# Running six expert tiles of a routed FFN during the routing of the last tokens

### Which function is being tuned?

```python
def gnn(x, adj, W1, b1, W3, b3, Wf, bf):           # x 2048 x 256, adj 2048 x 2048
    h = relu(adj @ (x @ W1) + b1)
    h = relu(adj @ (h @ W3) + b3)
    return tanh(h @ Wf + bf)

def ffn(x, gate_w, W1, W2, W3):                    # E = 8, D = 256, H = 1024
    w, idx = top_k(x @ gate_w, 2)
    w = softmax(w, axis=1)
    comb = zeros((T, E)).at[arange(T)[:, None], idx].add(w)
    out = zeros_like(x)
    for e in range(E):
        h = silu(x @ W1[e]) * (x @ W3[e])
        out = out + h @ W2[e] * comb[:, e:e + 1]
    return out

x = x + gnn(layernorm(x), adj, ...)
x = x + ffn(layernorm(x), ...)
```

### What was edited?

Choices no longer go through one-hot matmuls. Each chunk's eight groups of 128 choices are stored as pairs (token, weight) at their places in a table in DRAM by indirect DMAs of the GpSimd, and the list of places is loaded back with one DMA at the end. After the first chunk the experts are put in order of their counts so far, and weights are loaded in that order. The first three tiles of the two fullest experts hold choices of the first two chunks alone: where there are fewer than 384 of those, later choices start behind the third tile. These six tiles are read from the table early and computed while the last chunk goes through its projection, norm, gate and choices, in an order written out by hand for each engine. The rest of the tiles follow as before, in the new order of experts. The lines below are the core of it: the DMA issue, the GpSimd's order, the new helpers, what the TensorE loses, and the orders of ScalarE (beginning) and TensorE.

```diff
+    FIRST = 3
+    EARLY = 2 * FIRST
...
+            rows_out(0)
+            sp.wait_ge(s_order, 1)
+            e0 = expert_at(slice(0, 1))
+            e1 = expert_at(slice(1, 2))
+            for n in range(3):
+                expert_load(sp, e0, n)
+            rows_out(1)
+            sp.wait_ge(s_scat, 16 * 2 * CT)
+            first_slots(e0, 0, 1, 0)
+            for n in range(2):
+                sp.wait_ge(s_ew, n + 1)
+                expert_load(sp, e1, n)
+            sp.wait_ge(s_clean, 16)
+            rows_out(2)
+            sp.wait_ge(s_ew, 3)
+            expert_load(sp, e1, 2)
+            sp.wait_ge(s_scat, 16 * 4 * CT)
+            first_slots(e0, 1, FIRST, 1)
+            first_slots(e1, 0, FIRST, FIRST)
+            rows_out(3)
+            sp.wait_ge(s_scat, 16 * 2 * NT)
+            sp.wait_ge(s_lo, 2 * S1)
+            sp.wait_ge(s_mm, 2 * S1)
+            sp.dma_start(info[:, :, :], slots.rearrange("(q s) v -> q s v", s=P)).then_inc(s_inf, 16)
...
+            def scatter(c):
+
+                pool.wait_ge(s_qs, c + 1)
+                for n in range(2 * CT):
+                    nc.gpsimd.indirect_dma_start(
+                        out=slots[:, :], out_offset=bass.IndirectOffsetOnAxis(ap=gsl[:, c, n:n + 1], axis=0),
+                        in_=val[:, c, n, :], in_offset=None, bounds_check=E * N - 1).then_inc(s_scat, 16)
...
+            pool.wait_ge(s_none, 16)
+            scatter(0)
+            pool.wait_ge(s_fidx, 1)
+            pool.wait_ge(s_zero, 32)
+            pool.wait_ge(s_xn1st, 16)
+            first_gather(0)
+            scatter(1)
+            pool.wait_ge(s_fidx, 2)
+            pool.wait_ge(s_xn1st, 32)
+            pool.wait_ge(s_up, CT * (NC - 1))
+            for t in range(1, EARLY):
+                pool.wait_ge(s_xge, 16 * t)
+                first_gather(t)
+            scatter(2)
+            pool.wait_ge(s_x1st, 32)
+            first_add(0)
+            first_add(1)
+            scatter(3)
+            first_add(2)
             pool.wait_ge(s_slots, 1)
-            pool.wait_ge(s_zero, 32)
             pool.wait_ge(s_xn1st, 16 * NC)
...
+            def expert_order():
+
+                dve.wait_ge(s_const, 4)
+                settle(nc.vector.scalar_tensor_tensor(out=order_key[:, :], in0=cnt_sb[:, :], scalar=8.0,
+                                                      in1=key8[:, :], op0=ALU.mult, op1=ALU.add))
...
+            def places_held():
+
+                settle(nc.vector.tensor_scalar(extra[:, :], cnt_sb[:, :], -1.0, float(FIRST * P), ALU.mult, ALU.add))
+                settle(nc.vector.scalar_tensor_tensor(out=extra[:, :], in0=extra[:, :], scalar=0.0, in1=hold[:, :],
+                                                      op0=ALU.max, op1=ALU.mult))
...
+            def places(c):
+
+                dve.wait_ge(s_pos, c + 1)
+                nc.vector.tensor_copy(cnt_sb[:, :], cnt_p)
+                pos = pos_p.rearrange("p (i e) -> p i e", e=E)
+                if c >= 2:
+                    settle(nc.vector.tensor_tensor(posx[:, :, :], pos, extra[:, :].unsqueeze(1).to_broadcast([P, CT, E]),
+                                                   ALU.add))
+                    pos = posx[:, :, :]
...
-            def slot_map(c, n):
-
-                m = 2 * CT * c + n
-                pe.wait_ge(s_oh, m + 1)
-                pe.wait_ge(s_ohw, m + 1)
-                q, _, s3, _ = oh_slot(c, n)
-                nc.tensor.matmul(info_p[:, 0:3 * P], q, s3, start=(m == 0),
-                                 stop=(m == 2 * NT - 1)).then_inc(s_inf, 1)
...
-            for k in range(NT + 1):
-                token_work(NC - 2, NT + k)
-                token_work(NC - 1, k)
...
+            def slot_lists():
+
+                pe.wait_ge(s_sel, 1)
+                pe.wait_ge(s_inf, 16)
+                for a, b in enumerate((sel_p, wt_p)):
+                    last = nc.tensor.matmul(b, info[:, :, a], sel[:, 0:TILES], start=True, stop=True)
+                last.then_inc(s_selp, 1)
...
+            hidden2(NC - 1)
+            gap_exp(2)
+            tanh(3, 0)
+            tanh(3, 1)
+            first_silu(0, 0)
+            first_silu(0, 1)
+            first_xe_hi(1)
+            first_he_hi(0, 0)
+            roots(2 * NC)
+            first_silu(1, 0)
+            first_xe_hi(2)
+            first_he_hi(0, 1)
+            xn_T(3, 0)
+            first_silu(1, 1)
+            xn_T(3, 1)
+            act.wait_ge(s_lo, 2 * S1)
+            third_hi(1, 1, 0)
+
+            first_y(0)
+            first_he_hi(1, 0)
+            first_silu(2, 0)
+            first_xe_hi(3)
...
+            first_up(0, 0)
+            wf_rows(3, 0)
+            wf_rows(3, 1)
+            first_up(0, 1)
+            positions(2)
+            first_rows_T(1)
+
+            first_hidden_T(0, 0)
+            first_up(1, 0)
+            first_rows_T(2)
+            first_hidden_T(0, 1)
+            xn_T(3, 0)
+            first_up(1, 1)
+            xn_T(3, 1)
+            gate(3, 0)
+            first_down(0)
+
+            first_hidden_T(1, 0)
+            gate(3, 1)
+            first_up(2, 0)
+            first_rows_T(3)
+            first_hidden_T(1, 1)
+            first_up(2, 1)
+            positions(3)
+            first_down(1)
+
+            first_hidden_T(2, 0)
+            first_up(3, 0)
+            first_rows_T(4)
+            first_hidden_T(2, 1)
+            first_up(3, 1)
+            first_down(2)
+
+            first_hidden_T(3, 0)
+            first_up(4, 0)
+            first_rows_T(5)
+            first_hidden_T(3, 1)
+            first_up(4, 1)
+            slot_lists()
+            first_down(3)
+
+            first_hidden_T(4, 0)
+            first_up(5, 0)
+            first_hidden_T(4, 1)
+            first_up(5, 1)
             rows_T(0)
-            pe.wait_ge(s_ew, 2)
-            pe.wait_ge(s_xelo, 1)
-            up_from(0, 0)
+            first_down(4)
+
+            first_hidden_T(5, 0)
+            first_up(EARLY, 0)
+            first_hidden_T(5, 1)
+            first_up(EARLY, 1)
             rows_T(1)
```

More of the change, by code:

```diff
@@ L107, in gnn_and_routed_ffn @@
         wt = sb("wt", [P, TILES], F32)
+        first_info = sb("first_info", [P, EARLY, 2], F32)
+        first_idx = sb("first_idx", [P, EARLY], I32)
+        order = sb("order", [P, E], U32)
+        order_f = sb("order_f", [P, E], F32)
+        order_key = sb("order_key", [P, E], F32)
+        key8 = sb("key8", [P, E], F32)
+        rank_of = sb("rank_of", [P, E, E], F32)
+        eq_r = sb("eq_r", [P, E], F32)
+        hold = sb("hold", [P, E], F32)
+        extra = sb("extra", [P, E], F32)
+        pe_of = sb("pe_of", [P, 1], F32)
+        kq_main = sb("kq_main", [P, 1], F32)
         idx_st = sb("idx_st", [P, YR, 1], I32)
@@ L143, in gnn_and_routed_ffn @@
         cnt_i = cut(E).bitcast(I32)
+        posx = cut(CT, E)
+        cnt_sb = cut(E)
         tl = cut(2, E)
@@ L168, in gnn_and_routed_ffn, with token_out, xnT_out @@
         x_p = [bank[2], bank[3]]
-        info_p = bank[5]
         gate_p = bank[4][:, 0:CT * E]
         pos_p = bank[4][:, CT * E:2 * CT * E]
[L172 to L180, removed]
-            m = 2 * CT * c + n
[L185 to L188, removed]
+        cnt_p = bank[4][:, 2 * CT * E:2 * CT * E + E]
+        sel_p = bank[7][:, 0:TILES]
+        wt_p = bank[7][:, P:P + TILES]
+        def token_out(c, i):
+            if c == NC - 1:
+                return bank[(7, 5)[i // 2]][:, (i % 2) * D:(i % 2 + 1) * D]
+            return (sm + acc[c % 2])[i][:, 0:D]
+        def xnT_out(i):
+            return bank[7][:, (i % 2) * D:(i % 2 + 1) * D]
         up_p = bank[0:4]
@@ L373, in _, with expert_at, first_slots @@
                     residual(c + 1)
[L374 to L382, removed]
+            def expert_at(rank):
+                return sp.value_load(order[0:1, rank].bitcast(I32), min_val=0, max_val=E - 1)
+            def first_slots(e, q0, q1, t):
+                one = slots.rearrange("(e q p) v -> e p q v", e=E, p=P)[bass.ds(e, 1), :, q0:q1, :]
+                sp.dma_start(first_info[:, t:t + q1 - q0, :], one.rearrange("o p q v -> p (o q) v")).then_inc(s_finf, 16)
+            sp.wait_ge(s_zero, 32)
+            later = table[N // 2:N, :].rearrange("(t p) d -> t p d", p=P)
+            sp.dma_start(later, table[N:N + P, :].unsqueeze(0).to_broadcast([NT // 2, P, D])).then_inc(s_clean, 16)
+            rows_out(0)
[22 more added lines that the diff above has]
+            sp.dma_start(info[:, :, :], slots.rearrange("(q s) v -> q s v", s=P)).then_inc(s_inf, 16)
+            with sp.Fori(2, E) as r:
+                e = expert_at(bass.ds(r, 1))
                 for n in range(3):
-                    sp.wait_ge(s_ew, 3 * (e - 1) + n + 1)
+                    sp.wait_ge(s_ew, 3 * (r - 1) + n + 1)
                     expert_load(sp, e, n)
@@ L446, in wait_now, with add_rows, first_add, main_add @@
                 pool.sem_inc(s_alone, 1)
```

(248 more changed lines are left out.)

509 lines of the change are left out of this document (249 added, 260 removed).

### What does the profiler show before the change?

One profiled execution on the slowest core, in us unless ns is written; L12 is line 12 of the kernel. 1 busy time (PEld: TensorE's weight loads), 2 busy tenths in 40 slices (PEclk: granted clock), 3 DMA queues, 4 the chain that ended last, 5 costly groups with the idle time before them and its releaser, 6 DMA issues.

```text
span 689.7 us, 11781 instructions
## 1 busy us (share of the span) xinstructions
PE 626.9 (91%) x3501; PEld 530.7 (77%) x3502; DVE 363.2 (53%) x851; ACT 331.9 (48%) x658; POOL 117.2 (17%) x105
## 2 busy tenths in 40 slices
PE   1999999999999898975699999999998999999991
PEld 1888888887867676752488889888887888888881
DVE  3686444464656878568673333556664363333330
ACT  1567564766545766545543233546653443232330
POOL 3000000000000000000523322244234332333211
PEclk9999999999999999965799999999999999999997
DMA  8985000000016010610482111354565111111111
GB/s 291 347 323 199 0 1 1 1 31 1 1 37 237 31 62 31 244 62 0 137 296 44 32 18 28 72 171 144 174 182 154 29 17 30 30 30 27 20 14 17
DMA packets 32295, 61.55 MB, mean 89 GB/s; under 512 B 2978, under 2 KB 24868, under 8 KB 30212
## 3 DMA queue, kind: packets, MB, share of 16 engines
q1 hardware_dynamic: 25060, 51.13, 21.3%
q0 software_dynamic: 6912, 9.70, 8.2%
q10 hardware_dynamic: 288, 0.26, 0.1%
HBM read 52.05 MB, written 9.04 MB: 89 GB/s over the span
## 4 chain that ended last, share of the span: by engine, by line
PE 83%; DVE 7%; ACT 3%; issue 2%; DMA 2%; POOL 0%; SPq 0%; ACTq 0%; DVEq 0%; POOLq 0%
PE bank L1259 42%; PE bank L1144 8%; PE bank L1146 8%; PE bank L1145 7%; PE bank L1120 4%; PE bank L1304 4%; PE bank L1183 3%; DMA adj_s<-in_adj 2%; PE bank L1157 2%; PE bank L1108 2%; PE bank L1199 1%; PE bank L1252 1%; DVE ring L741 1%; PE bank L1181 1%; DVE ew L1030 1%
## 5 line engine op out<-in xcount | busy, mean ns | idle before, releaser
L1259 PE MATMUL bank<-ew,xeT 128*128 128x512 f32 x840 | 201.6, 396 | 4.5 <-DVE ew L1030 3.5
L1259 PEld LDWEIGHTS bank<-ew,xeT 128*128 128x128 f32 x840 | 156.3, 189 | 36.6 <-issue 5.3
L741 DVE TENSOR_TENSOR ring<-adj_s,ring 128x512 fp32r<-128x512 f32 x128 | 87.8, 688 | 67.9 <-ACT adj_s L505 41.5
L1144 PE MATMUL bank<-ring,Z 128*128 128x512 f32 x256 | 110.2, 431 | 6.5 <-DVE ring L741 6.1
L1259 PE MATMUL bank<-ew,heT 128*128 128x256 f32 x840 | 109.3, 286 | 6.0 <-issue 3.8
L438 POOL DMA_INDIRECT xg<-ffn_in_rows,idx x39 | 55.4, 1421 | 328.9 <-DVE idx L981 317.3
L1259 PEld LDWEIGHTS bank<-ew,heT 128*128 128x128 f32 x840 | 102.8, 192 | 7.5 <-issue 7.4
L1146 PE MATMUL bank<-ring,Z 128*128 128x512 f32 x256 | 101.2, 395 | 0.0
L1145 PE MATMUL bank<-ring,Z 128*128 128x512 f32 x256 | 100.6, 393 | 0.0
L454 POOL DMA_INDIRECT out<-y_st,idx_st x35 | 55.6, 1588 | 230.8 <-ACT y_st L627 212.4
L645 ACT ACTIVATE sil<-bank 128x512 f32<-128x512 f32 x70 | 41.8, 597 | 108.9 <-PE bank L1259 108.9
(11 more groups left out here) (161 smaller groups left out, 653.9 us busy)
## 6 DMA issues: line engine op xcount, KB each, us to landing
w_raw<-in_L_ffn_W SPq DMA_DIRECT2D x24, 1024.0 KB, 5.5
adj_s<-in_adj SPq DMA_DIRECT2D x16, 1024.0 KB, 6.7
x_in<-in_x SPq DMA_DIRECT2D x4, 512.0 KB, 5.3
x_res<-in_x SPq DMA_DIRECT2D x4, 512.0 KB, 3.6
out<-x SPq DMA_DIRECT2D x4, 512.0 KB, 2.9
ffn_in_rows<-x_res SPq DMA_DIRECT2D x4, 512.0 KB, 2.9
xg<-ffn_in_rows,idx POOLq DMA_INDIRECT x39, 2.9
out<-y_st,idx_st POOLq DMA_INDIRECT x35, 3.8
```

The lines of the kernel that those rows point to most:

```text
L741: nc.vector.tensor_tensor(lo, src, hi, ALU.subtract).then_inc(s_lo, 1)
L1144: nc.tensor.matmul(a, zh, hi, start=(jb == 0), stop=False)
L1259: last = nc.tensor.matmul(out_ap, stat[:, sl, k, :], w_at(k, wl), start=(k == k0 and sl == wl == 0), stop=(k == k1 - 1 and sl == 1))
```

### How fast was the old version?

| | |
|---|---|
| median of 3 runs | 691.86 us |
| profiled execution | 691.64 us, span 689.7 us |
| PE busy | 626.9 us, 91% of the span |
| DVE busy | 363.2 us, 53% |
| ACT busy | 331.9 us, 48% |
| POOL busy | 117.2 us, 17% |
| mean granted TensorE clock | 0.965 of full speed |

### What did the forecast say?

The prediction took the VectorE's routing chain to bound the kernel before the tiles, the saturated TensorE afterwards. Gains of 28 us there and about 4 in layer 2 gave 691.9 - 32 = 660 us, between 647 and 676.

### What happened to the run time?

The kernel now needs 3.3% less time.

The kernel takes 668.72 us (median of 4 runs, 666.09 to 671.28) against 692.08 us before in the same comparison: a ratio of 0.9672, 95% interval 0.9645 to 0.9699, so 23 us faster. The profiled execution after the change took 671.28 us with a span of 669.2 us (before 691.64 and 689.7).

A forecast was written before the change was run, and what follows sets the result against it.

The forecast's parts named there:

- What bounds the stretch: Between layer 2's last products and the first tiles: the chain of routing on the VectorE, TensorE busy 5.48 us at clock 0.50.
- What remains in that stretch: From the last chunk's eviction to the first tiles: TensorE's own share, waits between engines and the list's landing stay unfilled.
- 10 us of the TensorE's own routing: In the last chunk: projection, transposes and gate stay on the TensorE, about 10 us.
- 8 us of waits between the alternating engines: In the last chunk's routing: waits where in-order engines alternate between routing and tiles, some 8 us.
- 5 us behind the list: Behind the sixth early tile: 5 us expected to show of the last chunk's stores, landing, reload and first gather.
- The gain there: From the last chunk's eviction to the last down product: 26 of 54 us stay, a gain of 28 us.
- all 54 us: From the last chunk's eviction to the last down product: 384.8 us less 35 tiles at 9.44 us (330.4).
- Layer 2: In layer 2, where the TensorE is also near full: the one-hot matmuls that leave give about 4 us more.
- The smallest experts: Where the smallest experts now come together: their weights must be split in time, 3 us stay.
- The prediction's way to a slower kernel: Waits in the hand-written order keep the clock at 0.50; six tiles take 57 us more, about 715 us; slower: chance 0.04.
- No tile was added: In the tile count: no added tile expected; two added by the places held back would cost 19 us, leaving 679.

### Why was the prediction right in its direction and too large in its size?

**The cause.** The change gains because six tiles of 9.44 us run while the last chunk is routed, in time that the TensorE had filled only in part. Between the end of layer 2 (the last chunk's eviction) and the up products of the main loop's second tile there were 51.6 us with one tile in them, but for its down products; now there are 85.5 us with seven. With every part of the change kept but the six tiles put behind the routing and the list, the kernel took 698.9 us, against 668.7 with the change and 692.1 before. Neither the table in DRAM nor the order of the experts carries the gain.

**What bounds the stretch: right.** The prediction had read that routing on the VectorE bounds this stretch and that the TensorE idles there at half clock. The choices of the last chunk do not come faster now. Their places are ready 38.8 us after the eviction (287.8 to 326.6), since every engine alternates between routing and tiles; before, it was some 24 us (291.4 to 315.5). The longer chain costs less than the idle time did.

**What remains in that stretch: right in sum, not in its parts.** Predicted were 10 us of the TensorE's own routing, 8 us of waits between the alternating engines and 5 us behind the list, 23 us together. Measured: 85.5 us, less six tiles (56.6) and the pieces of the main loop's first tile in it (5.47 + 0.22 + 0.87), leave 22.3 us. The TensorE's own routing is 8.0 us of that (projection 5.5, transposes 0.9, gate 1.6). Behind the list it is some 3 us: a wait of 1.6 us, and 1.4 us by the lower clock there, as the 24 down products behind it took 4.25 us in place of 2.88 (the granted clock is 0.83 from 340 to 350 us). The rest, some 11 us for the 8 predicted, is left to the alternation by subtraction; 3.4 us of it are waits for copies of the first two main tiles' rows, which the VectorE makes only after its work for the tile ahead. That the sum came out is thus in part luck. The chain to the list has no slack: with the last chunk's stores issued twice, 8 more of them, the wait for the list went from 1.6 to 9.6 us and the kernel to 681.3 us.

**The gain there: the step that failed.** Of the 384.8 us from the end of layer 2 to the last down product, the prediction took all 54 us that were not 35 tiles at their steady pace for time in which tiles could run. Only 45.1 us lay in the stretch of the routing (51.63 less 6.56). The other 9.3 were in the run of the tiles themselves: 6.8 us in 33 intervals (318.32 against 33 x 9.44) and 2.5 us around the last tile (14.81 against 9.44 + 2.88). They stayed: 5.4 us in 27 intervals and 4.3 us at the last tile, whose down product took 4.63 us (3.14 before; the granted clock is 0.72 from 645 to 651 us). The prediction had kept only 3 us there, for the smallest experts; it was 9.8. So the stretch gave 45.1 - 22.3 = 22.8 us, and not 54 - 23 = 31.

**The tail: left out.** From the end of the last down product to the end of the span it was 13.5 us and is 18.9. The main loops still run to a bound of 39 tiles, though only 29 are left for them, so at the end ten that do not exist are passed instead of four, with their gathers, register loads and branches. With the bound lowered by six the kernel took 664.9 us and the tail 13.8 us. Leaving out nine of the ten surplus gathers alone brought the tail to 17.1 us; that leaves the greater part to the passes. The Trainium skill, in "Runtime: NRT & Kernel Launch", section "Instruction fetch mechanics", says that a taken branch to code that isn't loaded makes an engine wait for its fetch; that would fit, but no run here separates branches from register loads.

**Layer 2: right.** 4 us were predicted from the one-hot matmuls that leave it, and the last eviction ends 3.6 us earlier (287.80 for 291.43). No run takes out these matmuls alone.

**The smallest experts: no cost of their own.** 3 us were predicted for the splitting of their weights when they come together at the end. There is one such wait of 1.4 us before the last tile; over all, a tile of the main loop loses 0.20 us as before (5.4 us in 27 intervals, 6.8 in 33).

**The clock and the ways to a slower kernel.** The prediction's way to a slower kernel was that the clock stays at half; its sum for that, 660 and 57 us, makes 717 and not 715. The clock was granted in full through most of the stretch (0.83 from 340 to 350 us, where the list is waited for). It is the smaller part of the gain: the kernel before, with matmuls of no use in the waits and the clock at 1.00 from 310 to 320 us, took 690.1 us, a ratio of 0.9962 with an interval up to 1.0005. As these matmuls also delay the routing, the clock can be worth more than that, but by an estimate from that run's chain no more than some 10 us. No tile was added either; there are 840 up products in both kernels, so both have 35 tiles.

The sum by the profiled spans: 22.8 + 3.6 us, plus 1.4 us less lost between main tiles, as they are six fewer, less 1.85 at the last tile and 5.4 in the tail, are 20.5 us (689.7 to 669.2). By the medians it was 23.4, where 32 were predicted.

### What carries over to other kernels?

Before counting idle time as room for moved work, split it by place: only the part that lies where the work moves can be filled, and losses spread over the main loop stay there. When work is taken out of a loop with a fixed bound, lower the bound with it, since the empty passes behind the last real one are on the path to the end (here about 5 us for six). A latency chain may grow by half (24 to 39 us here) and still pay, as long as the engine that bounds the kernel is busy over it.

### What did the runs show of the hardware?

With the change two indirect stores of the GpSimd took 3.03 and 2.00 us (from 310.89 and 335.10 us) where the others took 0.97 to 1.18; both started beside a VectorE operation of 2.29 us on 128x2048 float32 elements (from 310.78 and 333.96 us), and both ended 0.85 us after it.

```profile
310.78 2.29 DVE L1246 TENSOR_TENSOR ew<-w_raw,ew 128x2048 fp32r<-128x2048 f32 x1 [1.65 <-issue]
...
333.96 2.29 DVE L1246 TENSOR_TENSOR ew<-w_raw,ew 128x2048 fp32r<-128x2048 f32 x1 [0.71 <-issue]
...
310.89 3.03 POOL L479 DMA_INDIRECT slot_rows<-val,route  x1 [0.30 <-issue]
...
335.10 2.00 POOL L479 DMA_INDIRECT slot_rows<-val,route  x1 [0.30 <-issue]
```

The Trainium skill, in "SBUF — State Buffer", section "SBUF: two separate sides", tells of a port pair that the VectorE and the GpSimd share and hold exclusively; the two rows agree with it, and no run here tries it by itself.

The ScalarE stood still for something that the profile calls remote, while the GpSimd issued the last chunk's stores and shortly after: with the change for 5.2 us in all, 3.4 of them ahead of an output's scaling, with these eight stores issued twice for 15.7 us, and for 11.5 us when the last chunk was routed ahead of the tiles. Beside the eight stores of the chunk before (304.3 to 316.5 us with the change) there is no such wait. What held it stays open.
